# A TensorE wait for one half of the shared down-projection weight, put at two places in the opening stage

**Trace summary.** How to read it: one execution, slowest core, us unless ns; L and a number is a source line. 1 busy time by engine, 2 the same in 40 slices (tenths; PEclk the granted TensorE clock), 3 DMA queues, 4 the chain that set the end, 5 groups by cost and what they waited for, 6 DMA issues and landing times.

```text
span 775.3 us, 21328 instructions
## 1 busy us (share of the span) xinstructions
PE 755.6 (97%) x6938; PEld 643.3 (83%) x6938; DVE 467.4 (60%) x1162; ACT 447.7 (58%) x862; POOL 229.7 (30%) x272
## 2 busy tenths in 40 slices
PE   4899999999999999999999999999999999999998
PEld 3688877777777777999899988888888888888887
DVE  5778758878887688445454544444444444436776
ACT  5466447666667784465655655555444555444552
POOL 2254424656566763022122211221221221220000
PEclk9899999999999999999999999999999999999999
DMA  9632321565656867765522567647465647304564
GB/s 307 202 124 98 106 87 56 183 230 214 225 185 232 301 228 251 221 173 128 167 67 68 132 178 213 180 125 216 127 176 159 172 133 216 96 28 143 164 204 151
DMA packets 104669, 129.19 MB, mean 167 GB/s; under 512 B 60240, under 2 KB 86192, under 8 KB 98208
## 3 DMA queue, kind: packets, MB, share of 16 engines
q1 hardware_dynamic: 79504, 106.20, 44.3%
q0 software_dynamic: 6480, 17.77, 6.2%
q10 hardware_dynamic: 18624, 4.46, 2.9%
HBM read 88.27 MB, written 40.13 MB: 166 GB/s over the span
## 4 chain that ended last, share of the span: by engine, by line
PE 89%; DVE 4%; issue 2%; ACT 2%; DMA 1%; SPq 0%; another core or an unknown queue 0%; ACTq 0%; POOL 0%; DVEq 0%; POOLq 0%
PE ps_v L1389 33%; PE ps_h L1369 32%; PE ps_v L1525 10%; PE ps_h L1461 10%; PE ps_t L1475 3%; ACT h L782 1%; DVE h_split L986 1%; DMA x_split<-slots_x 1%; PE ps_t L1318 1%; PE ps_v L1318 0%; DVE xn L948 0%; ACT h_split L788 0%; DMA acc<-in_L_attn_q_dram 0%; DVE v_split L1047 0%
## 5 line engine op out<-in xcount | busy, mean ns | idle before, releaser
L986 DVE TENSOR_TENSOR h_split<-h,h_split 128x512 f16<-128x512 f32 (+1 forms) x224 | 142.7, 642 | 162.4 <-ACT h_split L788 139.0
L782 ACT ACTIVATE h<-ps_h,b_fc 128x256 f32<-128x256 f32 (+1 forms) x320 | 125.7, 443 | 156.5 <-PE ps_h L1369 156.5
L1369 PE MATMUL ps_h<-x_t,w_split 128*128 128x256 f16 (+1 forms) x1920 | 193.3, 261 | 0.4 <-DVE x_t L1187 0.3
L1389 PE MATMUL ps_v<-w_stage,h_split 128*128 128x256 f16 x1704 | 192.6, 273 | 0.3 <-DVE h_split L986 0.3
L1369 PEld LDWEIGHTS ps_h<-x_t,w_split 128*128 128x128 f16 x1920 | 170.3, 98 | 17.9 <-DVE x_t L1187 0.5
L1389 PEld LDWEIGHTS ps_v<-w_stage,h_split 128*128 128x128 f16 x1704 | 166.3, 98 | 19.5 <-issue 0.5
L726 POOL DMA_INDIRECT tokens_y<-prob,to_i x71 | 73.5, 1036 | 326.0 <-DMA tokens_y<-prob,to_i 183.9
L788 ACT CAST h_split<-h 128x512 f16<-128x512 f32 (+1 forms) x224 | 130.7, 584 | 10.1
L782 ACT ACTIVATE h<-ps_h,b_t 128x256 f32<-128x256 f32 x128 | 53.4, 467 | 70.1 <-PE ps_h L1369 66.9
L1369 PE MATMUL ps_h<-x_t,w_shared 128*128 128x256 f16 x756 | 87.4, 276 | 4.0 <-DVE w_shared L1013 4.0
L1525 PE MATMUL ps_v<-v_split,p_t 128*128 128x256 f16 x768 | 88.9, 272 | 0.0
(11 more groups left out here) (157 smaller groups left out, 591.6 us busy)
## 6 DMA issues: line engine op xcount, KB each, us to landing
w_split<-wpack SPq DMA_DIRECT2D x17, 1024.0 KB, 5.5
w_stage<-wpack SPq DMA_DIRECT2D x17, 1024.0 KB, 5.4
wpack<-w_split SPq DMA_DIRECT2D x8, 1024.0 KB
wpack<-h_split SPq DMA_DIRECT2D x8, 1024.0 KB, 5.0
y_rows<-tokens_y SPq DMA_DIRECT2D x32, 256.0 KB, 3.3
b_pj<-bias_e SPq DMA_DIRECT2D x40, 128.5 KB
w_stage<-in_L_ffn_Wfc_dram SPq DMA_DIRECT2D x4, 1024.0 KB
scale_b<-key_scale SPq DMA_DIRECT2D x8, 512.0 KB, 6.1
```

Of the source, the lines that this page charges most:

```text
L782: ins = nc.scalar.activation(h32[:, hc, 0:n], ps_h[:, hc * TILE:hc * TILE + n], ACT.Gelu_apprx_tanh, bias=bias[:, hc:hc + 1], scale=1.0 / WS)
L986: ve.tensor_tensor(h_split[par][:, 1, 2 * b:2 * b + 2, 0:n], h32[:, 2 * b:2 * b + 2, 0:n], h_split[par][:, 0, 2 * b:2 * b + 2, 0:n], ALU.s ...
L1369: ins = mm(ps_h[:, hc * TILE:hc * TILE + cols], wv[:, wl, c, hc * P:(hc + 1) * P], x[:, xl * DC + c, 0:cols], start=n == 0, stop=n == 3 * ...
L1389: ins = mm(ps_y[a][:, :], h_split[par][:, xl, c, a * P:(a + 1) * P], wv[:, wl, c, :], start=n == 0, stop=n == 3 * HC - 1)
```

**Old kernel.**

| What | Value |
|---|---|
| median of 3 runs | 775.47 us (775.29 to 775.96) |
| profiled execution: its own time | 777.09 us |
| its span in the trace | 775.3 us |
| TensorE matmul busy | 755.6 us, 97% of the span |
| VectorE busy | 467.4 us, 60% |
| ScalarE busy | 447.7 us, 58% |
| share of the chain that ended last | TensorE 89%, VectorE 4%, issue 2%, ScalarE 2%, DMA 1% |

**Task.**

```python
def reference(q, k, v, ..., Wfc_s, bfc_s, Wproj_s, bproj_s, Wr, Wfc, bfc, Wproj, bproj):
    x  = q                                  # 8 x 512 x 256, taken as 4096 tokens x 256
    xn = layernorm(x)
    qk = einsum('bsd,btd->bst', xn, k)      # 1024 keys
    attn = einsum('bst,btv->bsv', softmax(qk * scale), v)
    shared = new_gelu(xn @ Wfc_s + bfc_s) @ Wproj_s + bproj_s     # 256 -> 1024 -> 256
    gate = top-2 of softmax(xn @ Wr) over 8 experts, renormalised
    routed = sum over e: (new_gelu(xn @ Wfc[e] + bfc[e]) @ Wproj[e] + bproj[e]) * gate[e]
    return x + attn + shared + routed
```

**Change tried.** One wait of TensorE, `pe.wait_ge(s_wlo, 2)`, which holds until both pieces of the low half of `w_shared[1]` are written, moves from ahead of the loop into the loop's first turn, behind the up-projection of tile 1 and ahead of the first down-projection. Nothing else differs.

```diff
             tr1(1)
             rank(0)
             router(1)
-            pe.wait_ge(s_wlo, 2)
...
             for i in range(1, NA):
                 up_shared(i, i)
                 if i >= 4:
                     transpose_keys(i - 4)
+                if i == 1:
+                    pe.wait_ge(s_wlo, 2)
                 down(i - 1, 1 - i % 2, w_shared[1], (0,))
                 rank(i)
                 tr1(i + 1)
```

**Predicted.** TensorE was taken to bound the whole run, with most of its local gain lost to VectorE's list. VectorE's idle times, 0.86 + 0.44 = 1.30 us, gave 775.47 - 1.30 = 774.2 us, range 772.6 to 775.3 us.

**Effect.** Run time stayed within half a per cent, down by 0.3%.

| What | Before | After |
|---|---|---|
| median of 8 runs | 775.38 us | 772.78 us (772.11 to 773.29) |
| ratio after to before, 95% interval | | 0.997 (0.996 to 0.998) |
| profiled execution: its own time | 777.09 us | 772.84 us |
| its span in the trace | 775.3 us | 771.1 us |
| TensorE matmul busy | 755.6 us, 97% | 755.3 us, 98% |

The kernel is 2.60 us faster by the medians. One of the eight runs before took 1332.02 us, for a reason that is not known; without it the median before is 775.29 us and the gain 2.51 us. In a later set of 22 runs the kernel before has a median of 775.02 us, which makes it 2.24 us.

What follows compares the result with a forecast made beforehand.

Steps and rivals of the forecast that it cites:

- the up-projection starts near 19.05 us: TensorE, tile 1: the up-projection doesn't read the awaited weight, so it starts near 19.05 and ends between 24.5 and 26.2 us.
- the down-projection then finds its weight ready: First down-projection: finds the weight ready, and its last hidden half, which VectorE ends at 24.16 us.
- most of it is lost again to VectorE's list: Tile 2's transpose: TensorE comes four to five and a half us earlier, but tile 2's normalising and splitting wait in VectorE's list.
- the prediction's way to the other side: Between down-projection and transposes: TensorE stands still from about 27 to 29.4 us, the clock falls again, giving 775.9 us.
- the gain summed from two idle times of VectorE: VectorE gains the idle time that ended on ScalarE's GELU output of tile 1, before two hidden halves: 0.86 + 0.44 = 1.30 us.
- the 0.88 us of VectorE ahead of its first read of a down-projection's result: VectorE, ahead of the first eviction: if this 0.88 us idle time goes too, the gain is 2.18 us.
- a second fall of the clock, at 1.74 us on top of the time: TensorE's new stop between down-projection and transposes lowers the clock once more, costing another 1.74 us: 775.9 us.
- the lower end of the range: Whole kernel: the predicted range's lower end, 772.6 us.
- the largest gain that was added up, 2.18 us: VectorE: the 1.30 us sum plus the 0.88 us ahead of the first eviction, 2.18 us.
- The outcome called likeliest: Whole kernel: time within 0.2% of before, chance 0.55; faster by over 0.2% (below 773.9 us) had 0.40, slower 0.05.

**Why the prediction was right in its range and short in its sum.**

**Main cause.** The wait that moved was worth little by its length; what it cost was the slow clock behind it. With the wait left in its old place and TensorE kept busy through it by 36 matmuls that nothing reads, the up-projection of tile 1 started at 23.06 us as late as ever, but ran in 5.41 us instead of 6.98 to 7.47. The median span was 771.0 us, the same as with the change, against 773.25 us before. With the wait moved and its new idle time filled in the same way the span was 770.55 us, so at a full clock the place of the wait is worth 0.45 us.

The change does not do away with the slow clock; it moves it to where it costs less. Up to the start of tile 2's up-projection, counted from the start of tile 1's router, TensorE saves the wait and the slow clock, 4.11 + 1.58 us, and hands back 2.30 us of new waiting and 1.67 us of slow clock behind it, 1.72 us net. On TensorE's own steps that is a shorter wait and as much slow clock as before. But of the new slow stretch only about half a microsecond reaches the end: with the clock held full there, TensorE stood 0.62 and 0.24 us ahead of the routers of tiles 2 and 3 instead.

**Right: the up-projection starts near 19.05 us, and the down-projection then finds its weight ready.** They started at 19.07 and 24.47 us; the last input that the down-projection needs was written at 24.33 us.

**Right: most of it is lost again to VectorE's list.** Of the 5.69 us saved TensorE handed back 3.97, and it stood 2.13 us ahead of tile 2's transposes, up to 29.49 us, where the prediction's way to the other side had a stop until about 29.4 us. With one more VectorE operation of 1.22 us in that list the idle time became 3.10 us, and the kernel took 774.32 us, 1.54 us more.

**Wrong: the gain summed from two idle times of VectorE, 0.86 + 0.44 = 1.30 us.** The two idle times did vanish, and VectorE came to its split of tile 2 1.22 us sooner, counted from tile 1's router (28.74 - 18.87 = 9.87 us against 29.80 - 18.71 = 11.09). But they don't measure what TensorE gains, and the second is no steady size: it was 0.28, 0.75 and 0.77 us in three more traces of the kernel before. In the first trace of before TensorE had no idle time from 23.02 us until it came to tile 3's router, near 47 us: behind the wait it was its own limit, and VectorE followed. The sum should have been taken on TensorE, step by step over the same stretch, which gives 1.72 us between the profiled executions before and after, and 1.56 to 2.05 us against three further traces of the kernel before. The measured gain was 2.60 us (2.24 us against the larger set).

**Wrong: the 0.88 us of VectorE ahead of its first read of a down-projection's result, as a term that might go.** It belonged to one execution. Three more traces of the same kernel don't have it, nor an idle time of 1.72 us ahead of VectorE's copy of tile 3, whose releaser has no name in the profile. There were two signs. The 0.88 us are put down to TensorE's half down-projection, but that had ended at 30.00 + 2.78 = 32.78 us, before the idle time began at 34.08 - 0.88 = 33.20. And the traced execution took 777.09 us, 1.6 us over the median of the runs beside it.

**Mis-sized: a second fall of the clock, at 1.74 us on top of the time.** It came, and the half down-projection behind the new idle time took 4.45 us instead of 2.78. But with that idle time filled by 20 unread matmuls the kernel took 772.32 us, only 0.46 us less, and the span was 0.45 us shorter. The 0.81 us won at tile 2 shrank to 0.32 us by tile 7, the last of the opening stage. In between VectorE held TensorE ahead of tile 3's router, and was itself held by ScalarE, which waited 1.55 us for the scatter of an earlier tile. So the fall cost about half a microsecond net, and not the 1.74 us that would have made the kernel slower.

**Luck.** The measured 772.78 us lies 0.18 us above the lower end of the range, and the lower end had no working: the largest gain that was added up, 2.18 us, leads to 773.3 us. The outcome called likeliest, a time within 0.2% of before, did not come; the kernel became 0.3% faster, which had a chance of 0.40.

The Trainium skill says of TensorE's clock, in "TensorE: Matmul & The Clock Gate", section "What's actually happening", that "the default state is throttled, and activity releases the throttle". The traces agree: the clock was 0.50 after the wait of 3.96 us and 1.00 when the same stretch was filled. The same section says that the moment of the rise differs from run to run of one kernel; the up-projection behind the wait took 6.98, 7.14, 7.45 and 7.47 us in four traces.

**Open.** Between the 1.56 to 2.05 us that the traces account for and the 2.24 to 2.60 us of the medians some tenths of a microsecond remain. Tile 1's router started at 18.68 and 18.71 us in two traces of the kernel before, and at 19.32 and 19.44 us in two more, taken on another chip than the second of these; one execution had stalls of its own. Whether the change has a part in any of that was not tried. The change's own runs stand in another set than the runs with a filled wait, and the kernel before differs by 0.36 us between the two sets (775.38 against 775.02).

**What to carry to other kernels.**

Price an idle time of TensorE by what runs behind it as well as by its length: here the clock it cost was the part that counted, and keeping the engine busy gave the same span as moving the wait. Take the sum on the engine that is busy behind the wait, step by step to the next point that both versions share, and set against it what the next releaser's own list allows. When the profiled execution lies clearly above the median, don't build a term on an idle time that has no named releaser, or one that had ended before the idle time began, until a second trace shows it again.

**What the runs showed of the hardware that was not expected.**

After the change TensorE's clock did not fall while the engine stood still. It was 1.00 (2.4 GHz) from 27.5 to 30.4 us, through the idle time that ended at 29.49 us and most of a microsecond beyond, and 0.50 (1.2 GHz) from 30.5 to 33.5 us, while TensorE was busy without a break; from 34 us on it was 1.00 again. In the trace with the idle time filled it did not fall at all, so the fall goes back to the idle time. In the first trace of the kernel before it fell within the wait, between 19.5 and 20 us, less than a microsecond after TensorE had fallen idle at 19.05.

A longer idle time need not cost the clock each time. The change lost it to 2.13 us of idle time. With VectorE later, 0.56 + 2.54 us left it at 1.00 in the traced execution, while ten other runs of that kernel show a mean clock of 0.997 or 0.998 and take 0.3 to 1.7 us longer.
